# Cross-attention on Trainium2: the value products moved directly behind the score products in TensorE's order

## What was changed

`weigh(n - 1)` stood behind the maxima's products, the side item, the output projection and the turn of a step. It now stands directly behind `scores(n)`, ahead of all of them. Nothing else is touched: the same instructions, tiles and banks, and the other engines' orders stay.

```diff
                     scores(n)
+                    if n >= 1:
+                        weigh(n - 1)
                     todo = maxima_at(n)
                     if todo:
                         max_item(*todo[0])
                     x = side_item(n)
                     if x is not None:
                         make_side(x)
                     j = out_at(n)
                     if j is not None:
                         out_project(j)
                     if s == 18 and b >= 1:
                         turn_y(b - 1)
-                    if n >= 1:
-                        weigh(n - 1)
                     if pair % 2 == 0 and pair >= 2 and c == 3:
                         denominators(pair // 2 - 1)
```

## The computation

```python
def layer(x, ctx, mask, ...):
    x = x + causal_filter(layernorm(x))                       # tanh(W_out . conv(silu(W_in x)))
    x = x + cross_attention_1(ctx, layernorm(x), mask, ...)   # the change is here
    x = x + ffn(layernorm(x))
    ...                                                       # second layer: attention, attention, experts

def cross_attention_1(features, latents, key_mask, ...):      # H = 16, DH = 64, scale = 1/8
    f, lat = layer_norm(features), layer_norm(latents)
    q = heads(lat @ Wq) * scale
    kv = concatenate([f, lat], axis=1)                        # 77 + 512 keys
    k, v = heads(kv @ Wk), heads(kv @ Wv)
    sim = where(full_mask == 0, -inf, q @ k.T)
    p = softmax(sim - max(sim))
    return merge(p @ v) @ Wo
```

## Where the time went without the edit

| | |
|---|---|
| time, median of 3 | 1191.59 us |
| the profiled execution: time, span | 1193.28 us, 1191.2 us |
| TensorE busy, whole span | 1044.7 us (88%) |
| VectorE, ScalarE, GpSimd busy | 781.8, 623.7, 539.6 us |
| the stage: GpSimd's sums, first and last start | 84.4 and 577.9 us |
| 300 to 350 us: TensorE, VectorE, ScalarE, GpSimd busy | 50.00, 25.87, 25.37, 28.37 us |
| 350 to 400 us: the same | 48.94, 32.72, 27.89, 28.25 us |
| granted clock, 100 to 550 us | 1.00 |
| 84 to 575 us: TensorE's waits for `x_rdenl` (inverse denominators, low part) | 8.9 us in 7 waits, longest 2.5 us |

### Profiler output for the unedited kernel

How to read it: one execution, slowest core, us unless ns; L and a number is a source line. 1 busy time by engine, 2 the same in 40 slices (tenths; PEclk the granted TensorE clock), 3 DMA queues, 4 the chain that set the end, 5 groups by cost and what they waited for, 6 DMA issues and landing times. The chain is left out here.

```text
span 1191.2 us, 17564 instructions
## 1 busy us (share of the span) xinstructions
PE 1044.7 (88%) x6166; PEld 421.4 (35%) x6166; DVE 781.8 (66%) x1598; ACT 623.7 (52%) x1086; POOL 539.6 (45%) x391
## 2 busy tenths in 40 slices
PE   3579999999999999999878888889768886799997
PEld 2223323232232323232233334344334453444443
DVE  6875565656555664666278677676379886766665
ACT  5345655555455545454445655665537663545453
POOL 5515665656565566566330222222247441155554
PEclk9689999999999999999989999999979998899998
DMA  5000000000000000000030000000000000000000
GB/s 159 1 1 1 1 1 1 1 1 1 1 1 2 1 1 1 1 1 1 1 117 10 10 11 8 13 10 11 1 1 1 1 1 1 1 1 10 10 9 10
DMA packets 10849, 12.35 MB, mean 10 GB/s; under 512 B 2005, under 2 KB 9739, under 8 KB 10507
## 3 DMA queue, kind: packets, MB, share of 16 engines
q1 hardware_dynamic: 10763, 11.22, 3.0%
HBM read 8.07 MB, written 1.05 MB: 8 GB/s over the span
## 5 line engine op out<-in xcount | busy, mean ns | idle before, releaser
L613 POOL TENSOR_TENSOR x_acc<-x_acc,x_p 128x1024 f32<-128x1024 f32 (+1 forms) x95 | 224.1, 2359 | 83.6 <-ACT x_p L840 82.1
L690 DVE TENSOR_REDUCE x_pm<-psum 128x2 f32<-128x1024 f32 x128 | 156.6, 1225 | 121.6 <-PE psum L69 121.4
L840 ACT ACTIVATE x_p<-psum 128x512 f32<-128x512 f32 x256 | 138.9, 595 | 154.4 <-PE psum L69 154.4
L69 PE MATMUL psum<-x_p,x_v 128*64 128x512 f32 (+1 forms) x640 | 173.6, 620 | 0.0
L1321 DVE TENSOR_REDUCE a_nm<-psum 128x2 f16<-128x768 f32 (+1 forms) x96 | 100.6, 1052 | 57.4 <-PE psum L69 57.1
L1213 POOL TENSOR_SCALAR_AFFINE_SELECT a_p<-a_p 128x512 f32<-128x512 f32 x64 | 49.0, 766 | 196.5 <-ACT a_p L1498 196.5
L613 POOL TENSOR_TENSOR x_acc<-x_p 128x1024 f32<-128x1024 f32 x32 | 75.2, 2350 | 138.0 <-ACT x_p L840 138.0
L2132 POOL TENSOR_TENSOR moe_hl<-moe_hm,moe_hh 128x512 f16<-128x512 f32 x68 | 79.0, 1162 | 118.1 <-ACT moe_hh L2258 118.1
L1498 ACT ACTIVATE a_p<-psum 128x1024 f32<-128x1024 f32 (+1 forms) x96 | 84.6, 881 | 72.2 <-PE psum L69 71.4
L1817 POOL TENSOR_TENSOR x_e<-x_e,x_ge 128x462 f32<-128x462 f32 (+1 forms) x48 | 50.4, 1055 | 55.6 <-ACT x_e L1947 55.4
L2264 ACT ACTIVATE moe_sg<-psum 128x512 f32<-128x512 f32 x68 | 40.6, 597 | 65.7 <-PE psum L69 65.2
(11 more groups left out here) (385 smaller groups left out, 2198.4 us busy)
## 6 DMA issues: line engine op xcount, KB each, us to landing
ffn_gu<-in_gate_up SPq DMA_DIRECT2D x1, 2176.0 KB, 8.6
a_kbd<-a_kg SPq DMA_DIRECT2D x64, 32.0 KB, 1.8
ffn_dn<-in_down SPq DMA_DIRECT2D x1, 1088.0 KB, 10.9
xall<-in_x SPq DMA_DIRECT2D x4, 256.0 KB, 3.4
out<-xall SPq DMA_DIRECT2D x4, 256.0 KB, 2.3
wT<-in_square SPq DMA_DIRECT2D x1, 704.0 KB, 6.6
xw<-in_L_xattn_Wq SPq DMA_DIRECT2D x1, 512.0 KB, 6.4
xw<-in_L_xattn_Wk SPq DMA_DIRECT2D x1, 512.0 KB, 7.2
```

Of the source, the lines that this page charges most:

```text
L69: return nc.tensor.matmul(o, lhsT, rhs, start=start, stop=stop, skip_group_check=True)
L613: nc.gpsimd.tensor_tensor(dst, first, pr[0:k, c, :, :], ALU.add).then_inc(sum_done, 1)
L690: ins = nc.vector.tensor_reduce(pm[:, g, c, k::2, 0], psum[:, w:w + 2, :], AX.X, ALU.max)
L840: nc.scalar.activation(pr[0:k, c, e, :], psum[0:k, S0 + e, :], ACT.Exp, bias=mcol[0:C, b:b + 1] if c == NT else 0.0).then_inc(exp_done, 1)
```

## Timing with the edit

Run time went up by 1.0%.

The changed kernel took 1203.12 us (median of 4, 1201.89 to 1205.33) beside 1191.69 us for the kernel before: a ratio of 1.0102, with an interval of 1.0088 to 1.0116. It is slower by about 11.4 us. The stage itself, from the start of GpSimd's first sum to that of TensorE's last product of a sum for the denominators, went from 84.4 to 581.6 us (497.2 us) to 83.8 to 591.9 us (508.1 us): the loss of 10.9 us lies there.

A forecast was written before the change was run, and what follows sets the result against it. The prediction took TensorE to bound the stage: 1191.6 + 13 (changes of kind) + 11 (new wait for ScalarE's copy) = about 1215 us, with x_rdenl waits staying near 8.9 us. It predicted 1214 us, range 1202 to 1222 us.

The forecast's parts named there:

- TensorE bounds the stage: Whole stage: TensorE busy for all 50.00 us in 300 to 350 us, so what lengthens its order lengthens the kernel.
- one more change of kind in a step: TensorE's order in 133 steps: four changes of kind instead of three, about 0.1 us each, 13 us more.
- A new wait for ScalarE's copy of the finished output in 27 pairs: Value products of a pair's first block wait for the copy into x_oT: 0.4 us in each of 27 pairs, 11 us.
- The waits for the low inverse stay near their 8.9 us: TensorE's waits for x_rdenl: value products come before them, but VectorE's maximum, ahead of the low inverse, comes as much later.

## Afterwards

### Why the prediction was right on the direction and too high on the size

The prediction was 1214 us, in a range of 1202 to 1222 us, from three statements about the stage; the kernel took 1203.12 us beside 1191.69 us. It had the main cause right, one term too large, and one step wrong, and it left out two effects of 1.9 and 1.3 us that nearly cancel. That 1214 us was too high by 11 us is for the most part the step that was wrong (7.3 us) and the term that was too large (5.5 us).

The main cause of the 11.4 us is that the value products now part the scores from the maxima's products, so that TensorE changes its way of using the array once more in each of 133 steps, at 0.1 us each: 13 us.

**TensorE bounds the stage, so what lengthens its order lengthens the kernel: right.** In 300 to 350 us of the trace before it was busy for all 50.00 us at a granted clock of 1.00 (2.4 GHz), and the clock was 1.00 in the same stretch after the change too.

**The main cause is one more change of kind in a step: right, about 13 us.** TensorE's products use the array in three ways here: 64 rows (scores, and the products for the maxima), all of it (the side items, which prepare queries, keys, values and inverse denominators for later), 64 columns (values). Behind a float16 product of 512 columns another kind follows 0.31 us after its start, and its own kind after 0.22 us. Scores, maxima, side, values had three such changes in a step; scores, values, maxima, side has four, and the same step went from 2.95 to 3.05 us. With 133 such steps that is 13 us. Two runs bear it out, each with waits of its own that have to be taken off. With the value products kept ahead of the side item, but the maxima put back next to the scores (three changes), the kernel took 1185.06 us, 18 us less than the changed kernel and less than before the change; 6.3 us of the 18 us are shorter waits, so some 12 us belong to the kinds. With the value products left in place, but the maxima's products put inside the side item in 91 steps (five changes), it took 1213.9 us, 21.2 us more than the kernel before beside it, and its step grew by 0.21 us for two changes; 91 x 0.21 = 19 us are the kinds, and 2.4 us are waits. The Trainium skill, "TensorEngine Tiling (Array Packing)", section Key Properties, says that "Changing tiling mode (not just tile) drains the TensorE"; the 0.31 us beside 0.22 us in these traces agree.

**A new wait for ScalarE's copy of the finished output in 27 pairs: right in kind, too large in size.** The prediction had 0.4 us each, 11 us. The trace shows 0.26 us in 21 pairs, 5.5 us. The time of one wait was mis-sized in two places: the way from the copy's end to TensorE was put at 0.15 us, where the value products started 0.05 us after it (308.86 after 308.81 us), and ScalarE's start on the side item at 0.47 us behind its last product, where it was 0.41 us (307.73 after 307.32 us). The number of waits was too high by six: in these pairs an output projection lies between the side item and the next scores, so that the copy is done in time. With only this copy moved ahead on ScalarE, the changed kernel took 1196.46 us, 6.7 us less.

**The waits for the low inverse stay near their 8.9 us: wrong, and the larger part of the miss.** The low inverse is VectorE's operation that makes `x_rdenl`, the low part of the inverse denominators, and TensorE waits for it. The prediction said that value products moved ahead of these waits win nothing, as VectorE would begin the low inverse as much later. It did begin later, 1.26 us behind the start of GpSimd's addition and not 0.47 us, but its end did not depend on its start: in six of six places it ends 0.54 us after the addition that runs beside it, so that it took 2.42 us before and 1.64 us after, and 0.69 us where no addition ran. GpSimd's addition hangs on the exponentials, which follow the scores at once and were not moved back. So the value products filled six waits of 1.05 us and 1.0 us of a seventh: 7.3 us came back. With seven of those additions cut short in the kernel before, the low inverse took 0.69 to 0.75 us and the kernel 1181.55 us. The Trainium skill, "SBUF — State Buffer", section "SBUF: two separate sides", says of the ports shared by VectorE and GpSimd that a VectorE operation with two inputs in SBUF and a GpSimd operation that reads SBUF exclude each other for a whole instruction; these durations agree.

**Left out: a second new wait, and the clock.** Six side items now wait 0.32 us for VectorE to empty their bank: 1.9 us. A small operation of VectorE (16 columns) comes 1.11 us behind the start of GpSimd's addition, where it used to start together with it, and so ends with the addition, after 1.30 us and not 0.20 us. What brought time at the low inverse costs some here. The other way, the seventh wait for the low inverse was 2.53 us long before, and the granted clock behind it fell to 0.50 (1.2 GHz) for 3.4 us; it is 1.53 us long after, and the clock stayed at 1.00. That gave about 1.3 us back. The clock fell in the same place in the kernel with the maxima's products inside the side item, where the wait was 2.54 us, and did not in the other three, where it was 1.53, 1.53 and 0.40 us. No run changed this wait by itself.

The sum with the measured sizes is 13 + 5.5 + 1.9 - 7.3 - 1.3, about +11.8 us, beside +10.9 us in the stage's trace and +11.4 us in the time.

### What to carry to other kernels

On a TensorE that never idles, count in each step how often the array goes from rows to columns to the whole, and keep products of one way together: here each change of kind cost 0.1 us, about half of a 512-column product's 0.22 us. A long product may be moved in front of a known wait, but put it there without parting neighbours of one kind; with the waits that went with it, that was the difference between 1203 and 1185 us. When an order is changed, look also at the waits that it may create elsewhere: here two kinds of them cost 7.4 us together. When a wait is predicted through another engine's operation, look first at whether that operation's length is its own, by its shortest and its longest record.

### What the runs showed of the hardware beyond what was expected

- VectorE's low inverse (two inputs in SBUF) took 0.69 us alone, and 1.64 to 2.42 us beside GpSimd's additions, with its end 0.54 us after the addition's end in six of six places before and in six of six after. A seventh, beside several additions in a row, took 2.87 us before and 2.88 us after.
- Small operations of VectorE are held in the same way. One on 16 columns (L703) took 0.20 us in 15 of 16 places in the kernel before, where it started no later than the addition, and 1.24 to 1.31 us in 14 of 16 places in the kernel after, where it started 1.1 to 1.2 us behind the addition's start and ended 0.06 us behind its end. In the kernel before, one operation on 12 columns of `rs` (L166) took 0.11 us where no addition had begun and 2.31 us beside the additions (timeline, 540 to 552 us):

```profile
540.94 0.11 DVE L166 TENSOR_TENSOR rs<-rs 128x12 f32<-128x12 f32 x1
...
543.50 7.59 POOL L613 TENSOR_TENSOR x_acc<-x_acc,x_p 128x1024 f32<-128x1024 f32 x3
...
548.81 2.31 DVE L166 TENSOR_TENSOR rs<-rs 128x12 f32<-128x12 f32 x1
```

- After ScalarE's copy ended, TensorE's waiting product started 0.05 us later (308.86 after 308.81 us), less than the 0.15 us after VectorE's low inverse (297.65 after 297.50 us).
- Behind TensorE's wait of 2.53 us (to 549.04 us, kernel before) the granted clock was 0.50 from about 550.0 to 553.4 us, and two products of one kind stood 0.40 us apart (551.47 - 551.07) instead of 0.22 us. Behind the waits of 1.05 and 1.53 us at the other places and in the kernel after it stayed at 1.00.
